# Attention's last two rounds issued among five shared blocks, and the key stack cleared in two halves

## The edit

The steps of rounds 8 and 9 from step 14 on are cut in seven pieces and issued at places (block, chunk) inside the second step's early shared blocks, of which there are now five, not two; three are left behind the experts, and `COMBINED_AT` spreads the combining of the eight batches over those. The counting of expert blocks (`dve_blocks_of`) follows the last piece. The early shared blocks turn their output into the bank of the output product, since the attention's pieces use bank 7. The stack of keys is cleared in two halves: one once four shared blocks of the first step have read `xT`, the other once all eight have, behind the fills of `sorted_rows` and ahead of the expert loads. ScalarE's and VectorE's `round_` and `steps` are changed as TensorE's.

```diff
-        EARLY = 2
-        def pe_turned(pe, first):
+        EARLY = 5
+        AHEAD_OF_SHARED = 14
+        REST_AT = {(0, 2): (14, 18), (1, 0): (18, 45), (1, 2): (45, 62), (2, 0): (62, 66),
+                   (2, 2): (66, 73), (2, 3): (73, 114), (3, 1): (114, 128)}
+        def pe_turned(pe, first, rest=None):
             def beside(k, place):
                 b = k + 1
+                if rest and (k, place) in REST_AT:
+                    rest(*REST_AT[k, place])
...
+        def rows_bank(s, lo, par):
+            return O_BANK + par if s is sh[1] and not lo else Y_BANK
...
                 if c == 0:
                     wait(pe, s["yT"], k - 1)
+                    if s is sh[1] and not lo:
+                        wait(pe, s["rows"], k - 1)
...
-                    mm = pe.transpose(bank[:, Y_BANK, j * P:(j + 1) * P], yT[:, par, j * P:(j + 1) * P], ident[:, :])
+                    mm = pe.transpose(bank[:, rows_bank(s, lo, par), j * P:(j + 1) * P], yT[:, par, j * P:(j + 1) * P], ident[:, :])
...
-        def act_turned_again(act, first):
+        def act_turned_again(act, first, rest=None):
             def beside(k, place):
                 b = k + 1
+                if rest and (k, place) in REST_AT:
+                    rest(*REST_AT[k, place])
...
-        COMBINED_AT = ((), (), (0, 1), (2,), (3, 4), (5,), (6,), (7,))
-        def dve_turned_again(dve, first):
+        COMBINED_AT = ((), (0,), (1, 2), (3, 4), (5, 6, 7))
+        def dve_turned_again(dve, first, rest=None):
             def beside(k, place):
                 b = k + 1
+                if rest and (k, place) in REST_AT:
+                    rest(*REST_AT[k, place])
+                    if REST_AT[k, place][1] == 2 * STEPS:
+                        dve_blocks_of(dve, rt[1])
...
-                    dve.scalar_tensor_tensor(xk, bank[:, Y_BANK, :].rearrange("p (s d) -> p s d", d=D), 0.5, xk,
+                    dve.scalar_tensor_tensor(xk, bank[:, rows_bank(s, lo, par), :].rearrange("p (s d) -> p s d", d=D), 0.5, xk,
...
+                        if s is sh[1] and not lo and c == FC - 1 and k >= 2:
+                            rows(k - 2, par, half - 1)
                         h_low(k, c)
...
-                if exists(k - 2 - lo, count - lo):
+                if exists(k - 2 - lo, count - lo) and not (s is sh[1] and not lo and k < count):
                     rows(k - 2, par, half - 1)
...
             def body(k, par, half):
                 load(k, par, half)
-                if s is ex[0] and isinstance(k, int) and k == 1:
-                    sp.wait_ge(sh[0]["h_ps"], FC * NSH)
-                    for g in range(G):
-                        sp.dma_start(k_st[:, g, :, :].bitcast(F32),
-                                     probs[:, 0, :].unsqueeze(1).to_broadcast([P, R, SEQ])).then_inc(stack_zero, 16)
+            def clear(part):
+                sp.wait_ge(sh[0]["h_ps"], FC * NSH // 2 * (part + 1))
+                for g in (part, 2 + part):
+                    sp.dma_start(k_st[:, g, :, :].bitcast(F32),
+                                 probs[:, 0, :].unsqueeze(1).to_broadcast([P, R, SEQ])).then_inc(stack_zero, 16)
+            if s is ex[0]:
+                clear(0)
             sp.wait_ge(rt[f]["maths"], MATHS_ALL + 2)
             for e in range(E):
                 used = sp.value_load(size_i[0:1, e:e + 1], min_val=0, max_val=T)
                 sp.dma_start(xs[bass.ds(used + e * REGION, BLK), :].rearrange("(p s) d -> p s d", p=P),
                              no_tokens[:, :, :]).then_inc(rt[f]["filled"], 16)
+            if s is ex[0]:
+                clear(1)
...
+        def rest_of(round_):
+            def rest(first, last):
+                for t in range(BATCH, ROUNDS):
+                    a, b = (min(max(s - STEPS * (t - BATCH), 0), STEPS) for s in (first, last))
+                    round_(t, t % 2, t // 2, a, b)
+            return rest
...
-            def round_(t, par, half):
-                for s in range(STEPS):
+            def round_(t, par, half, first=0, last=STEPS):
+                for s in range(first, last):
...
-            steps(pe, FIRST_ROUND, ROUNDS, LOOP[0], LOOP[1], round_)
+            steps(pe, FIRST_ROUND, BATCH, LOOP[0], LOOP[1], round_)
+            rest = rest_of(round_)
+            rest(0, AHEAD_OF_SHARED)
+            return rest
...
-            dve_attention(dve)
-            dve_blocks_of(dve, rt[1])
-            dve_blocks(dve, sh[1], EARLY, False, dve_turned_again(dve, 0))
+            rest = dve_attention(dve)
+            dve_blocks(dve, sh[1], EARLY, False, dve_turned_again(dve, 0, rest))
...
-            act_attention(act)
-            act_blocks(act, sh[1], 1, EARLY, False, act_turned_again(act, 0))
+            rest = act_attention(act)
+            act_blocks(act, sh[1], 1, EARLY, False, act_turned_again(act, 0, rest))
...
-            pe_attention(pe)
+            rest = pe_attention(pe)
+            pe_blocks(pe, sh[1], EARLY, False, pe_turned(pe, 0, rest))
             pe.wait_ge(rt[1]["counted"], NSH)
-            pe_blocks(pe, sh[1], EARLY, False, pe_turned(pe, 0))
             pe_blocks(pe, ex[1], NEX, True)
```

More of the change, by code:

```diff
@@ L1099, in round_ @@
                         qk_parts(t, s - 1)
-            steps(act, FIRST_ROUND, ROUNDS, LOOP[0], LOOP[1], round_)
+            steps(act, FIRST_ROUND, BATCH, LOOP[0], LOOP[1], round_)
+            rest = rest_of(round_)
+            rest(0, AHEAD_OF_SHARED)
+            return rest
         TOP_AT, PLACE_AT = (5, 8, 12, 14, 17), (53, 55, 57)
@@ L1202, in round_ @@
                         misc(t, par, half, s)
-            steps(dve, FIRST_ROUND, ROUNDS, LOOP[0], LOOP[1], round_)
+            steps(dve, FIRST_ROUND, BATCH, LOOP[0], LOOP[1], round_)
+            rest = rest_of(round_)
+            rest(0, AHEAD_OF_SHARED)
+            return rest
         def pool_attention(pool):
```

## The program it belongs to

```python
def ffn(x, Wg, W1, b1, W2, b2, Ws1, bs1, Ws2, bs2):        # 8 experts, hidden width 512
    logits = x @ Wg
    top_vals, top_idx = top_k(logits, 2)
    top_w = softmax(top_vals)
    combine = zeros((T, 8)).at[arange(T)[:, None], top_idx].add(top_w)
    h = relu(einsum('td,edf->tef', x, W1) + b1)
    sparse = einsum('te,tef,efd->td', combine, h, W2) + combine @ b2
    shared = relu(x @ Ws1 + bs1) @ Ws2 + bs2
    return sparse + shared
def attn(x, Wq, bq, Wk, bk, Wv, bv, Wo, bo):               # 16 heads of 8 values
    scores = (heads(x @ Wq + bq) @ heads(x @ Wk + bk).T) / sqrt(8)
    return merge(softmax(scores) @ heads(x @ Wv + bv)) @ Wo + bo
x = x + 0.5 * ffn(layernorm(x)); x = x + attn(layernorm(x)); x = x + 0.5 * ffn(layernorm(x))
```

## The kernel as it stood

| | before |
|---|---|
| time, median of 3 | 1085.46 us (1084.14 to 1085.89) |
| the profiled execution | 1084.42 us, its span 1082.6 us |
| busy TensorE / VectorE / ScalarE / GpSimd | 87% / 79% / 64% / 42% |
| clear of `k_st`, 4 transfers of 1024 KB | 10.4 us from issue to landing (median) |
| pick of one batch, 512 KB | 4.4 us from issue to landing (median) |
| 120 to 130 us: DMA share, TensorE busy | 1.01, 6.62 of 10 us |
| 830 to 840 us: TensorE busy, granted clock | 3.61 of 10 us, 0.50 |
| 1070 to 1083 us: TensorE, VectorE busy | 2.60 and 8.25 of 13 us |

### Its profile

The page is one execution under the profiler, slowest core; times in us unless marked ns, Lnnn a source line. Parts: engine busy times, 40 slices in busy tenths (PEclk is TensorE's granted clock), DMA queues, the critical chain, the costliest instruction groups (busy, mean ns, idle before and its releaser), DMA issues. The chain is left out here.

```text
span 1082.6 us, 19282 instructions
## 1 busy us (share of the span) xinstructions
PE 942.7 (87%) x4864; PEld 615.9 (57%) x4864; DVE 854.5 (79%) x2150; ACT 696.5 (64%) x1232; POOL 459.8 (42%) x457
## 2 busy tenths in 40 slices
PE   3798489999627999999998999999996789999995
PEld 2576377777403455455554545555543567777674
DVE  6787479999528878888887889898953589999868
ACT  0466378888410776667676576766673478888784
POOL 4777238888721102011413204130304528888830
PEclk9999789999855999999999899999997789999998
DMA  6113745455214213130414014131100434455335
GB/s 184 48 48 129 236 120 158 155 158 156 72 59 139 77 35 115 36 113 21 134 36 129 25 35 133 35 98 35 56 3 23 146 117 156 156 156 156 101 103 157
DMA packets 88998, 109.54 MB, mean 101 GB/s; under 512 B 14617, under 2 KB 52633, under 8 KB 88921
## 3 DMA queue, kind: packets, MB, share of 16 engines
q1 hardware_dynamic: 78936, 88.09, 27.1%
q0 software_dynamic: 9984, 20.60, 5.8%
HBM read 62.41 MB, written 41.45 MB: 96 GB/s over the span
## 5 line engine op out<-in xcount | busy, mean ns | idle before, releaser
L1110 DVE TENSOR_REDUCE sb_nmax<-banks 128x1 f32<-128x512 f32 x512 | 331.2, 680 | 40.1 <-PE banks L949 33.9
L1048 ACT ACTIVATE sb_probs<-banks 128x512 f32<-128x512 f32 x320 | 179.4, 604 | 122.4 <-PE banks L958 119.1
L958 PE MATMUL banks<-sb_xb,sb_xT 128*128 128x512 f32 x512 | 228.8, 452 | 1.3 <-ACT sb_probs L1048 0.8
L949 PE MATMUL banks<-sb_xT,sb_xb 128*128 128x512 f32 x512 | 212.5, 423 | 18.9 <-DVE sb_nmax L1110 11.4
L807 POOL DMA_INDIRECT expert_rows<-sb_y_rows,sb_result_i x184 | 196.2, 1066 | 50.5 <-issue 49.7
L718 DVE TENSOR_TENSOR sb_h_lo<-banks,sb_h_hi 128x512 fp32r<-128x512 f32 x248 | 165.4, 685 | 42.3 <-ACT sb_h_hi L421 41.9
L958 PEld LDWEIGHTS banks<-sb_xb,sb_xT 128*128 128x128 f32 x512 | 96.1, 189 | 127.4 <-ACT sb_probs L1048 74.1
L421 ACT ACTIVATE sb_h_hi<-banks 128x512 fp32r<-128x512 f32 x248 | 148.8, 600 | 13.6 <-PE banks L308 1.7
L415 ACT ACTIVATE banks<-banks,sb_b_col 128x512 f32<-128x512 f32 x184 | 122.3, 665 | 26.9 <-PE banks L308 16.0
L949 PEld LDWEIGHTS banks<-sb_xT,sb_xb 128*128 128x128 f32 x512 | 99.4, 195 | 56.3 <-DVE sb_nmax L1110 36.6
L784 POOL DMA_INDIRECT sorted_rows<-sb_y_rows,sb_row_i x64 | 62.4, 976 | 94.1 <-DVE sb_row_i L553 76.9
(11 more groups left out here) (178 smaller groups left out, 1721.4 us busy)
## 6 DMA issues: line engine op xcount, KB each, us to landing
sb_w_raw<-in_L_ffn_W_dram SPq DMA_DIRECT2D x92, 256.0 KB
sb_x_rows<-sorted_rows SPq DMA_DIRECT2D x46, 260.0 KB
sb_picked<-expert_rows SPq DMA_DIRECT2D x16, 512.0 KB, 4.4
sb_xb<-q_stacks SPq DMA_DIRECT2D x32, 192.0 KB
sb_xT<-k_stacks SPq DMA_DIRECT2D x128, 48.0 KB
sorted_rows<-sb_no_tokens SPq DMA_DIRECT2D x16, 260.0 KB, 2.7
sb_xT<-sb_probs SPq DMA_DIRECT2D x4, 1024.0 KB, 10.4
q_stacks<-sb_qk_hi SPq DMA_DIRECT2D x14, 256.0 KB
```

The lines of the kernel that those rows point to most:

```text
L949: pe.matmul(bank[:, S_BANK + third(par, j), :], q_st[:, g, qt * P:(qt + 1) * P], k_st[:, g, r, :], start=True, stop=True).then_inc(at["s_p ...
L958: pe.matmul(bank[:, ST_BANK + third(par, s), :], k_st[:, g, r, kt * P:(kt + 1) * P], q_st[:, g, :], start=True, stop=True).then_inc(at["st ...
L1048: act.activation(ring(s), bank[:, ST_BANK + third(par, s), :], ACT.Exp).then_inc(at["probs"], 1)
L1110: dve.tensor_reduce(nmax[:, g % 2, r:r + 1, qt], bank[:, S_BANK + third(par, j):S_BANK + third(par, j) + 1, :], AX.X, ALU.max, negate=True ...
```

## On the chip

The kernel needs nearly the same time, 0.36% less.

| | before | after |
|---|---|---|
| time, median of 12 | 1085.62 us | 1081.43 us (1079.05 to 1085.06) |
| ratio to before, 95% interval | | 0.9964 [0.9952, 0.9977] |
| the profiled execution | 1084.42 us, span 1082.6 us | 1079.05 us, span 1077.3 us |
| first expert stage, first load to last copied rows | 176.88 us | 169.37 us |
| last division ahead of the shared blocks to first load of second step | 35.87 us | 43.31 us |

The account below looks back on a forecast made before the run. The prediction saw no single engine as the limit around the change: each stretch is a chain. Its terms, 5.5 - 4 + 3 = 4.5 us, were taken as 5.5 us off 1085.62 us, giving 1080 us, range 1070 to 1088.

Parts of the forecast that it names:

- all three terms: Clearing of the key stack 5.5 us gained, rest of the attention 4 us lost, tail 3 us gained.
- this term: First expert stage: clearing the key stack earlier removes about 5.5 us of its difference from the second stage.
- The prediction's yardstick: Second expert stage, 170.8 us with the same 23 blocks and no clearing, against 176.9 us for the first.
- the wrong loads: First expert stage: four 1 MB clearing transfers go out behind the first two expert blocks' loads and hold them up.
- 4 us for the chain: Rest of the attention, from 826 us: interleaved chain 7 us longer, 3 returned, 4 us charged.
- 3 us given back: Rest of the attention: better overlap and a warm clock return 3 of the 7 us the chain grows.
- that step: Rest of the attention: chain of 19.5 us becomes 27 us; first load follows the last routed rows by 16.3 us.
- three and a quarter blocks: Rest of the attention: about 6 us for each block and some 7 us of waits inside them make 27 us.
- not 3, and not three blocks: Tail: three blocks leave it, but picks and combining need some 28 of 31 us, so it gives 3 us.
- taken as 5.5: Whole kernel: the sum of 4.5 us was raised to 5.5 us, as the overlap may be better than charged.
- The way to a slower kernel: Interleaved chain grows by 14 us, delaying the first load as much; tail stays pick-bound; about 1089 us; chance of slower 0.14.

## Review

### Why the time came out near the prediction, and which terms were wrong

The prediction said 1080 us (1070 to 1088), faster; measured were 1081.43 us, ratio 0.9964 [0.9952, 0.9977]. Direction and time came out, but all three terms behind them were too small, and their errors cancelled, so that the time came so close is luck.

- **The main cause of the gain is the clearing of the key stack.** Done alone it took the kernel to 1079.50 us, from 1087.12 us of the kernel before beside it, ratio 0.9929 [0.9913, 0.9945]. Before, TensorE waited 6.14 us for the load of the third expert block, which had been issued behind 4 MB of zeros; with the clearing ahead of the loads that wait is gone, while the first load starts at 116.73 us, where it had started at 116.56. The prediction put this term at 5.5 us; the first expert stage shortened by 7.5 us, from 176.88 to 169.37. About 6.3 us of that are the wait, and 1.3 us come behind it, as the third block no longer starts after idle time at a granted clock of 0.79. The prediction's yardstick, the second expert stage of 170.8 us, was no floor: the four traces with the early clearing have the first stage at 169.3 to 170.0 us. The prediction also named the wrong loads: those of the first two blocks were issued ahead of the clearing and came on time. The third block's load was issued from 128.95 us, behind the zeros, which SyncE issued until 125.66 us, and was first used at 138.7; with the early clearing it was issued from 125.96 us and its rows were in use at 132.7. So some 3 of the 6 us are a later issue, and the other 3 lie between issue and use. The Trainium skill, "DMA: Bandwidth & Descriptors", section "Queues, rings and completion order", says that each DMA engine consumes its descriptors in ring order; the trace agrees, since use came 9.8 us behind the issue with the zeros ahead and 6.8 us without, but with the DMA engines full (share 1.00 from 122 to 140 us) it does not tell that order from shared bandwidth.
- **The rounds among the blocks made the kernel slower by themselves.** With the clearing as before and everything else of the change the ratio is 1.0020 [1.0010, 1.0031]. The chain that leads to the second expert stage grew by 7.4 us (35.87 to 43.31 us from the attention's last division to the first load), the tail gave back 4.9. The prediction charged 4 us for the chain: 27 us to the routed rows of the last batch in place of 19.5, less 3 us given back. Those rows came 29.1 us behind the division, 9.6 us more than before, so the gross length was near and nothing came back on the whole. Two things were wrong in that step. It hung the first load on the routed rows of the last batch, 16.3 us behind them; but GpSimd scatters two batches one behind the other, sixteen scatters at 1.26 us each and between them a copy that waits for the first eight to land, so the rows of the batch ahead of the last set it. The last batch's had 3.3 us to spare before and 0.9 after (none in the run with three pick buffers, so the two are close), so that 7.4 of the 9.6 us reached the load. And it spread the growth over three and a quarter blocks; in fact 5.9 of the 7.4 us fall in the first block, between the division and the sum of the attention's output (4.85 to 10.79 us), and 1.4 us among the scatters. There the first of the two products in between waited 4.8 us longer in TensorE's order, behind the turning of x for two blocks and products of the hidden layer, and the sum itself 1.6 us longer in VectorE's order, behind a block's work. That the first block's work is what delays these links is read from the order on the two engines; no run took that piece alone out of the block.
- **The blocks do not set that stretch.** With four early blocks in place of five the way from division to load stayed at 43.8 us, and TensorE stood 6.45 us for the first load, where with five blocks it stood 1.00 us. So the fifth block fills a wait. Overlap and a warm clock, of which the prediction expected 3 us back, gave little on the way to the load: the granted clock was 0.77 from 818 to 830 us, where most of the growth lies, and 1.00 from 826 to 845 us. The product with `Wo` took 0.9 us less (1.13 us, from 2.04 at 0.50), and the chain was longer all the same.
- **The tail gave 4.9 us, not 3, and not three blocks.** The reason stood: a pick lands in 4.4 us, is combined in 2.2 us, and there were two buffers. Two batches took 6.6 to 7.4 us, where the prediction had 7.1, and its 28 us for all the combining is what was measured (27.95 us, from 31.14). The term was too small because it left out the start: the first combining was moved ahead by one late block and came 14.4 us behind the last copied rows, where it had come 16.1 us behind them; it now waits 4.9 us for its pick, so the pick sets it. With a third buffer for picks added to the whole change, the combining took 22.7 us and the kernel reached 0.9896 [0.9876, 0.9916] of the kernel before, so behind the first pick it is the buffers that bound the tail.
- **The sum.** 7.5 - 7.4 + 4.9 = 5.0 us by the stages of the two traces, 4.2 us by the medians; the forecast 5.5 - 4 + 3 = 4.5 us, taken as 5.5. The way to a slower kernel that the prediction named (the chain grows by 14 us) went half of its length. Its price of about 1089 us for that does not follow from its terms: 1085.5 - 5.5 + 14 - 3 makes 1091 us.

The Trainium skill, "Perfetto Trace Analysis", section "Optimization Strategy", says that interleaving regimes with different most-contended engines may improve performance. Here TensorE, 3.61 of 10 us busy at 830 to 840 us before, was filled, and the rounds among five blocks, without the new clearing, measured 1.0020: idle time was filled, and the chain that the next stage waits for was made longer.

### What to carry to other kernels

A bulk transfer that nobody awaits soon still costs if urgent loads are issued behind it: move it to a stretch with idle DMA engines, price it by the wait that goes, and look at what is awaited next behind its new place. Work put into the gaps of a latency chain fills idle engines but takes its turn ahead of the chain's links, so follow the chain to what the next stage really waits for, here a queue of scatters two batches long. To keep its first links ahead of the filler is what this suggests; no run here tried it. When blocks are taken out of a tail, ask what bounds it next; here two pick buffers kept most of three blocks' time in the tail, and a third buffer shortened it by as much (4.7 us) as moving the blocks (4.9 us).

### What had not been expected of the hardware

The second half of the clearing, 2 MB from 106 us on, ran beside the last scatters, and the DMA share of 104 to 116 us rose from 0.24 to 0.70. The first load starts near its old place (116.73 us, from 116.56), but the second half is not free: the load waits for the last scatter to land, and from the end of that scatter's issue on GpSimd to the first load it took 3.2 us in both traces with the late clearing, and 3.7, 4.2, 4.8 and 6.2 us in the four with the early one. The longest is of the run in which the second half was issued latest, at 111.18 us. So 0.5 to 3.0 us of what the clearing gains went back there.

With the clearing gone from its loads the first expert stage is 0.3 to 1.5 us shorter than the second in the four traces that have it, with the same 23 blocks (169.37 and 170.62 us in the kernel after). As a stage of unchanged code differed by 1.8 us between two traces, that is not shown to be a difference.
